# Five-layer leaky tanh recurrence: layer 1's last two targets taken as one, layer 2's last sum formed from two kept sums

**Profiler page.** How to read it: one execution, slowest core, us unless ns; L and a number is a source line. 1 busy time by engine, 2 the same in 40 slices (tenths; PEclk the granted TensorE clock), 3 DMA queues, 4 the chain that set the end, 5 groups by cost and what they waited for, 6 DMA issues and landing times.

```text
span 878.7 us, 11070 instructions
## 1 busy us (share of the span) xinstructions
PE 863.3 (98%) x4055; PEld 409.2 (47%) x4055; DVE 677.3 (77%) x745; ACT 724.6 (82%) x1000; POOL 6.8 (1%) x20
## 2 busy tenths in 40 slices
PE   6999999999999999999999999999999999999997
PEld 4544444444445444444445444444444544444444
DVE  6597778778797777777887778778778787777885
ACT  4479989898787988989787898989878798898983
POOL 3000000000000000000000000000000000000000
PEclk9799999999999999999999999999999999999998
DMA  3000000000000000000000000000000000000000
GB/s 129 1 1 1 1 1 1 1 25 1 1 1 12 1 1 1 1 1 24 1 1 1 13 1 0 1 1 1 1 1 0 5 9 1 1 1 1 1 1 13
DMA packets 6365, 5.63 MB, mean 6 GB/s; under 512 B 412, under 2 KB 6312, under 8 KB 6312
## 3 DMA queue, kind: packets, MB, share of 16 engines
q1 hardware_dynamic: 6144, 4.92, 1.8%
q10 hardware_dynamic: 168, 0.01, 0.0%
HBM read 3.88 MB, written 1.05 MB: 6 GB/s over the span
## 4 chain that ended last, share of the span: by engine, by line
PE 95%; DVE 3%; ACT 1%; DMA 1%; issue 0%; SPq 0%
PE ps L183 92%; PE ps L365 1%; ACT tgt L456 1%; DVE t_lo L592 1%; DMA x_rows<-in_r_x_dram 1%; PE ps L276 1%; PE ps L285 1%; DVE t_hi L590 0%; PE ps L316 0%; DVE row_max L495 0%; DVE tgt L586 0%; DVE t_lo L516 0%; DVE g L620 0%; ACT u_sb L409 0%; DVE row_up L501 0%
## 5 line engine op out<-in xcount | busy, mean ns | idle before, releaser
L456 ACT ACTIVATE tgt<-ps,bias,back 128x512 f32<-128x512 f32 x624 | 468.8, 774 | 109.7 <-PE ps L183 108.6
L592 DVE SCALAR_TENSOR_TENSOR t_lo<-tgt,t_hi 128x1024 f16<-128x1024 f32 x312 | 382.2, 1225 | 164.2 <-ACT t_hi L467 156.7
L183 PE MATMUL ps<-t_lo,w_hi 128*128 128x512 f16 x1264 | 480.2, 380 | 0.8 <-DVE t_lo L592 0.7
L183 PE MATMUL ps<-t_hi,w_hi 128*128 128x512 f16 x1264 | 480.2, 380 | 0.0
L183 PE MATMUL ps<-t_hi,w_lo 128*128 128x512 f16 x1264 | 480.0, 380 | 0.0
L183 PEld LDWEIGHTS ps<-t_lo,w_hi 128*128 128x128 f16 x1264 | 124.0, 98 | 151.0 <-DVE t_lo L592 1.7
L183 PEld LDWEIGHTS ps<-t_hi,w_lo 128*128 128x128 f16 x1264 | 123.7, 98 | 150.0 <-issue 1.1
L183 PEld LDWEIGHTS ps<-t_hi,w_hi 128*128 128x128 f16 x1264 | 123.7, 98 | 147.7 <-issue 0.8
L590 DVE TENSOR_SCALAR t_hi<-tgt 128x1024 f16<-128x1024 f32 x217 | 149.0, 687 | 5.7 <-ACT tgt L456 5.3
L456 ACT ACTIVATE tgt<-u_sb,bias 128x512 f32<-128x512 f32 x206 | 136.2, 710 | 0.1
L609 DVE SCALAR_TENSOR_TENSOR g<-tgt,g 128x1024 f32<-128x1024 f32 x99 | 120.6, 1218 | 1.3 <-ACT tgt L456 1.3
(11 more groups left out here) (68 smaller groups left out, 134.6 us busy)
## 6 DMA issues: line engine op xcount, KB each, us to landing
x_rows<-in_r_x_dram SPq DMA_DIRECT2D x4, 512.0 KB, 3.4
w_rows<-in_L_rec_Ws_dram SPq DMA_DIRECT2D x5, 256.0 KB, 5.6
out_dram<-y_sb SPq DMA_DIRECT2D x4, 256.0 KB, 2.2
w_in_rows<-in_L_rec_W_in_dram SPq DMA_DIRECT2D x1, 256.0 KB, 4.3
head_rows<-in_L_rec_W_head_dram SPq DMA_DIRECT2D x1, 128.0 KB, 5.6
b_head_all<-in_L_rec_b_head_dram SPq DMA_DIRECT2D x1, 64.0 KB, 5.2
w_scale<-in_L_rec_scales_dram ACTq DMA_DIRECT2D x1, 2.5 KB, 3.3
bias_rows<-in_L_rec_b_in_dram ACTq DMA_DIRECT2D x1, 1.0 KB
```

Of the source, the lines that this page charges most:

```text
L183: last = nc.tensor.matmul(out, w[:, k, cols], v[:, k, :], start=(start and k == 0 and i == 0), stop=(k == HB - 1 and i == len(ops) - 1), s ...
L456: nc.scalar.activation(tgt[l][:, parity, o, :], source, ACT.Tanh, bias=bias[:, 1 + l, o:o + 1], scale=scale).then_inc(tanh_done[l], 1)
L592: nc.vector.scalar_tensor_tensor(out=t_lo[l][:, parity], in0=t, scalar=T_UP[w], in1=t_hi[l][:, parity], op0=ALU.mult, op1=ALU.subtract).th ...
```

**Old kernel.**

| what | before |
|---|---|
| median of three runs | 881.0 us |
| the profiled execution's own time / its span | 880.46 / 878.7 us |
| TensorE busy, mean granted clock | 863.3 us (98%), 0.991 |
| ScalarE busy | 724.6 us (82%) |
| VectorE busy | 677.3 us (77%) |
| share of TensorE on the chain that ended last | 95% |
| one tanh of 128x512 from PSUM / from u_sb | 774 / 710 ns |
| one fold, PSUM to PSUM, 128x1024 on ScalarE | 1008 ns |
| one high part of layer 1 on ScalarE, 128x1024 | 1046 ns |
| one low part on VectorE, 128x1024 | 1225 ns |

**Reference program.**

```python
x_emb = x @ W_in.T + b_in                    # x: 2048 x 256
Wsc = Ws * scales[:, None, None]             # five matrices, 256 x 256
h0 = zeros((5, 2048, 256))
def step(h, _):
    pre = concatenate([x_emb[None], h[:-1]], axis=0)
    tgt = tanh(einsum('lbi,loi->lbo', pre, Wsc) + bs[:, None, :])
    return 0.5 * h + 0.5 * tgt, None
h_final, _ = scan(step, h0, None, length=30)
return h_final[-1] @ W_head.T + b_head       # 2048 x 128
```

**Patch.** The ramp factors of waves 24 and 25 are 1 - 2^-25 and 1 - 2^-26, and are both taken as that of wave 24. Layer 1 then has 25 waves in a chunk. Layer 2's sum of wave 25 is z(24) + 2 (z(24) - z(23)) = 3 z(24) - 2 z(23): ScalarE keeps -2 z(23) in SBUF (z2_old) after the tanh of wave 23, and VectorE forms the sum (z2_again) from PSUM and z2_old; ScalarE takes its tanh from there. Layer 1's first target of every chunk is now made straight from u in PSUM, each half as soon as it is there, and u is copied to SBUF after that. Semaphore counts of layer 1 and of layer 2's products go by 25 a chunk.

```diff
...
+    WAVES1 = WAVES - 1
     TOTAL = NCH * WAVES
+    TOTAL1 = NCH * WAVES1
...
+    AGAIN_NEW, AGAIN_OLD = 3.0, -2.0
...
+        z2_old = sb("z2_old", [P, HB, CH])
+        z2_again = sb("z2_again", [P, HB, CH])
...
@@ product_u @@
                         last = passes_of_half(ps[:, SETUP_BANK + o, :], w_hi[:, 1], w_lo[:, 1], t0_hi, t0_lo, o, k, True)
-                last.then_inc(u_mm, 1)
+                    last.then_inc(u_mm, 1)
...
@@ TensorE, layer @@
-                w, parity = n % WAVES, n % 2
-                pe.wait_ge(split_done[l - 1], n + 1)
+                w = n % WAVES
+                m = n // WAVES * WAVES1 + w if l == 2 else n
+                parity = m % 2
+                pe.wait_ge(split_done[l - 1], m + 1)
                 if w in FOLD:
                     pe.wait_ge(folded[l], folds_until(n))
+                if l == 2 and w == WAVES1 - 1:
+                    pe.wait_ge(z2_kept, n // WAVES + 1)
+                if l == 2 and w == 0 and n > 0:
+                    pe.wait_ge(z2_made, n // WAVES)
...
-                    if 0 <= n < TOTAL:
+                    if 0 <= n < TOTAL and not (l == 2 and i == WAVES1):
                         layer(l, n)
...
@@ ScalarE @@
             def keep_u(c):
-                act.wait_ge(u_mm, c + 1)
+                act.wait_ge(tanh_done[1], HB * (WAVES1 * c + 1))
...
             def layer(l, n):
...
+                again = l == 2 and w == WAVES1
+                if again:
+                    act.wait_ge(z2_made, c + 1)
+                for o in range(HB):
+                    if l == 1 and w == 0:
+                        act.wait_ge(u_mm, HB * c + o + 1)
+                    elif l == 2 and not again:
+                        act.wait_ge(mm_done[2], HB * (c * WAVES1 + w) + o + 1)
+                    elif l > 2:
                         act.wait_ge(mm_done[l], HB * n + o + 1)
...
-                        source = ps[:, SETUP_BANK + o, :] if n == 0 else u_sb[:, o, :]
-                        scale = u_back_half[:, o:o + 1] if n == 0 else RAMP[w]
+                        source = ps[:, SETUP_BANK + o, :] if w == 0 else u_sb[:, o, :]
+                        scale = u_back_half[:, o:o + 1] if w == 0 else RAMP[w]
                     else:
-                        source = ps[:, Z_BANK[l] + o, :]
+                        source = z2_again[:, o, :] if again else ps[:, Z_BANK[l] + o, :]
...
+                if l == 2 and w == WAVES1 - 2:
+                    act.wait_ge(tanh_done[2], HB * (n + 1))
+                    if c > 0:
+                        act.wait_ge(z2_made, c)
+                    nc.scalar.mul(flat(z2_old[:]), flat(ps[:, Z_BANK[2]:Z_BANK[2] + HB, :]),
+                                  AGAIN_OLD).then_inc(z2_kept, 1)
...
-                    if 0 <= n < TOTAL:
+                    if 0 <= n < TOTAL and not (l == 1 and i == WAVES1):
                         layer(l, n)
-                    if l == 2 and s >= START_UP and i > 0 and s < TOTAL:
+                    if l == 1 and i == 0 and s < TOTAL:
+                        keep_u(c)
+                    if l == 2 and s >= START_UP and 0 < i < WAVES1 and s < TOTAL:
                         high_part(s)
-                if s == 0:
-                    keep_u(0)
...
-                    elif i == WAVES - 1:
-                        act.wait_ge(tanh_done[1], HB * WAVES * (c + 1))
-                        keep_u(c + 1)
...
@@ VectorE @@
+            def last_sum(c):
+                dve.wait_ge(tanh_done[2], HB * (c * WAVES + WAVES1))
+                dve.wait_ge(z2_kept, c + 1)
+                if c > 0:
+                    dve.wait_ge(tanh_done[2], HB * c * WAVES)
+                nc.vector.scalar_tensor_tensor(out=z2_again[:], in0=ps[:, Z_BANK[2]:Z_BANK[2] + HB, :],
+                                               scalar=AGAIN_NEW, in1=z2_old[:], op0=ALU.mult, op1=ALU.add
+                                               ).then_inc(z2_made, 1)
...
-                    if not 0 <= n < TOTAL:
+                    if not 0 <= n < TOTAL or l == 1 and i == WAVES1:
                         continue
...
+                    if l == 2 and n % WAVES == WAVES1 - 1:
+                        last_sum(c)
```

More of the change, by code:

```diff
@@ L27, in leaky_tanh_stack @@
     HALF = 0.5
+    AGAIN_NEW, AGAIN_OLD = 3.0, -2.0
     SUM_UP = [2.0 ** (w - WAVES + 1) for w in range(WAVES)]
     RAMP = [1.0 - 2.0 ** -(w + 1) for w in range(WAVES)]
+    assert all(1.0 - r <= 2.0 ** -25 for r in RAMP[WAVES1 - 1:])
     TOP = 15
@@ L164, in leaky_tanh_stack @@
         tanh_done = [None] + [sem(f"tanh_done{l}") for l in range(1, L)]
+        z2_kept = sem("z2_kept")
+        z2_made = sem("z2_made")
         folded = {l: sem(f"folded{l}") for l in range(2, L)}
@@ L434, in _ @@
             nc.scalar.copy(flat(head_hi[:]), ps[:, HEADT_BANK, 0:HB * OUT]).then_inc(head_hi_done, 1)
-            act.wait_ge(u_mm, 1)
             act.wait_ge(u_back_done, 2)
@@ L443, in layer @@
             def layer(l, n):
-                w, parity = n % WAVES, n % 2
-                for o in range(HB):
-                    if l > 1:
+                c, w = n // WAVES, n % WAVES
+                m = c * WAVES1 + w if l == 1 else n
+                parity = m % 2
+                again = l == 2 and w == WAVES1
+                if again:
+                    act.wait_ge(z2_made, c + 1)
+                for o in range(HB):
+                    if l == 1 and w == 0:
[3 more added lines that the diff above has]
+                    elif l > 2:
                         act.wait_ge(mm_done[l], HB * n + o + 1)
-                    if o == 0 and n >= 2:
-                        act.wait_ge(sum_done if l == LAST else split_done[l], n - 1)
+                    if o == 0 and m >= 2:
+                        act.wait_ge(sum_done if l == LAST else split_done[l], m - 1)
                     if l == 1:
-                        source = ps[:, SETUP_BANK + o, :] if n == 0 else u_sb[:, o, :]
-                        scale = u_back_half[:, o:o + 1] if n == 0 else RAMP[w]
+                        source = ps[:, SETUP_BANK + o, :] if w == 0 else u_sb[:, o, :]
+                        scale = u_back_half[:, o:o + 1] if w == 0 else RAMP[w]
                     else:
-                        source = ps[:, Z_BANK[l] + o, :]
+                        source = z2_again[:, o, :] if again else ps[:, Z_BANK[l] + o, :]
                         scale = back[:, POWER[w] - LEAST, l, o:o + 1]
@@ L461, in layer @@
                     nc.scalar.mul(z, z, FOLD[w + 1]).then_inc(folded[l], 1)
-            def high_part(n):
[L464 to L467, removed]
+                if l == 2 and w == WAVES1 - 2:
[4 more added lines that the diff above has]
+                                  AGAIN_OLD).then_inc(z2_kept, 1)
+            def high_part(n):
+                m = n // WAVES * WAVES1 + n % WAVES
+                act.wait_ge(tanh_done[1], HB * (m + 1))
+                if m >= 2:
+                    act.wait_ge(mm_done[2], HB * (m - 1))
+                nc.scalar.mul(flat(t_hi[1][:, m % 2]), flat(tgt[1][:, m % 2]), T_UP[n % WAVES]).then_inc(hi_part[1], 1)
             for s in range(TOTAL + LAST - 1):
@@ L577, in split @@
             def split(l, n, high_here):
-                w, parity = n % WAVES, n % 2
+                w = n % WAVES
+                m = n // WAVES * WAVES1 + w if l == 1 else n
+                parity = m % 2
                 t = tgt[l][:, parity]
-                dve.wait_ge(tanh_done[l], HB * (n + 1))
-                if n >= 2:
-                    dve.wait_ge(mm_done[l + 1], HB * (n - 1))
+                dve.wait_ge(tanh_done[l], HB * (m + 1))
+                if m >= 2:
+                    dve.wait_ge(mm_done[l + 1], HB * (m - 1))
                 if w == 0:
@@ L590, in split @@
                     nc.vector.tensor_scalar(t_hi[l][:, parity], t, T_UP[w], None, ALU.mult).then_inc(hi_part[l], 1)
-                dve.wait_ge(hi_part[l], n + 1)
+                dve.wait_ge(hi_part[l], m + 1)
                 nc.vector.scalar_tensor_tensor(out=t_lo[l][:, parity], in0=t, scalar=T_UP[w], in1=t_hi[l][:, parity],
                                                op0=ALU.mult, op1=ALU.subtract).then_inc(split_done[l], 1)
+            def last_sum(c):
[6 more added lines that the diff above has]
+                                               ).then_inc(z2_made, 1)
             def add_target(n):
```

**Outcome.** Faster: a run takes 1.4% less time than it did.

The kernel after took 868.07 us, the median of four runs (866.77 to 869.52), against 881.0 us before: a ratio of 0.986, 95% interval 0.9844 to 0.9877. Its profiled execution took 866.77 us, with a span of 865.0 us. The four runs lie in two groups: 866.8 and 867.0 us, with a mean granted clock of 0.994 and 0.995, and 869.1 and 869.5 us, at 0.992.

The account below looks back on a forecast made before the run. TensorE was taken to set the time where the change acts. 881.0 us less 10.4 for removed products and 0.7 at the start gave 869.9, with a few tenths for new waits 870.1 us, range 869.0 to 872.3.

Parts of the forecast that it names:

- The main cause: Layer 2 on TensorE: one product of twelve matmuls, 2.59 us, removed in each of four chunks, 10.4 us, all on the path.
- The boundary: Chunk boundaries: the next chunk's first target, its tanh ahead of u's copy, is ready at 231.0 us, 1.5 us to spare.
- the counter case: Four boundaries: TensorE idles over 3 us at each, its granted clock falls, about 884 us; slower was given 0.02.
- The formed sum: Layer 2's last sum per chunk: 1.2 us on VectorE, kept sum about 1.0 us on ScalarE, both within margin.
- The start: Kernel start, before the shared columns: releasing the tanh by halves takes about 0.7 us off TensorE's 2.8 us wait.
- The rival: Chunk boundaries, set up after the result: each gave more than 2.59 us, the clock plays no part; no chance given.

**Why the prediction was right in the steady part and missed the start.**

The prediction gave 870.1 us with a range of 869.0 to 872.3, from 10.4 us for the removed products of layer 2, 0.7 us for the earlier start and a few tenths of new waits taken off again; the median was 868.07 us. Of the 12.9 us measured, 10.3 are the removed products. The other 2.6 us came at the start, where the forecast had 0.7.

**The main cause, right.** TensorE issues a layer product in 2.59 us and has hardly a gap in the steady part (one wait of 0.4 us, in both kernels), so each of the four removed products of layer 2 shortened the kernel by its full length. The unbroken stretch from the first layer product's end to the start of the tail is 829.95 us before and 819.64 us after: 10.3 us. With the early start of the first chunk taken back and the rest of the change kept, the kernel took 870.75 us beside 880.75, 10.0 us less. This is the larger part of the measured 12.9 us, and it is shown.

**The boundary, right.** The step said that the next chunk's first target would be ready 1.5 us ahead of TensorE because its tanh no longer stands behind the copy of u; the counter case was that TensorE would idle for over 3 us at the boundaries, with 884 us. In the trace the low part was ready at 227.25 us and was wanted at 228.54, 1.3 us to spare, with no wait. With the old order put back at the later chunks, TensorE waited at all three boundaries, 0.61 us lost at each, and the kernel took 871.05 us beside 869.69. The steady part was then 1.9 us longer: the reordering is what made room for the whole gain.

**The formed sum, right.** Layer 2's last sum of a chunk took 1.22 us on VectorE, and keeping the sum that it is formed from took 1.02 us on ScalarE. Neither reached TensorE: its total wait for low parts stayed at 0.7 us, and the few tenths that the forecast added for new waits did not show.

**The start, mis-sized: the step that failed.** The prediction took the shortened wait for u's copy as the whole effect there, 0.7 us, with the work behind it as long as before. It put the effect of the clock there at nothing, without a reason. That work is not of fixed length. Behind the wait TensorE's granted clock is at the 1.2 GHz level for a while, 10.2 us in the profile before and 3.4 us in that after, so that 24 column matmuls took 5.25 us in the one and 2.81 in the other, and the first layer product 4.94 and 4.31. The shortened wait itself was sized about right: the columns began 0.7 us earlier. But the start of the kernel after came out 3.8 us shorter in its profile, 3.1 of them behind the wait; against the median it is 12.9 - 10.3 = 2.6 us.

**Most of that excess does not belong to the change.** The kernel after, unchanged, took 869.69 us in four further runs, which the forecast range holds, with the same steady part (819.61 us) and a start 3.2 us longer, 0.6 us shorter than that of the kernel before. Of its eight runs two lie near 866.9 us and six between 869.1 and 869.8; the kernel before has such runs too, in one set three of seven at 877.5 to 878.1 us where the others take 880.7 to 881.2. In the first comparison two of the four runs after were of the short kind and none of those before. Over all sets the short kind is two of eight after and six of thirty before, so this was the luck of a short set. Upper group against upper group the change gives about 11.3 us, lower against lower about 11.0. With the wait filled in both kernels by matmuls whose result is not used, the difference was 10.8 us, between starts that were still unlike. What the early start itself gives is about 1.1 us: 870.75 with it taken back against 869.69, and 880.75 against 879.68 with it alone in the kernel before. The first compares sets from two chips, on which the kernel before took 880.75 and 880.66 us; the second lies within its interval of no change. The rival, that the boundaries gave more than one product each, is refuted by the steady parts and by the kernel with the start taken back.

**Where the long start comes from.** About half of the 3.2 us is the half-clock stretch behind the wait, 6.8 us long instead of 3.4. The other half is ahead of u: the product of the two input matrices took 3.44 against 1.98 us for the same eight matmuls, all but one of which lasted 634 ns where all but one of the short start lasted 379 or 380, the durations of a matmul at half and at full clock. So both halves are TensorE's clock.

**Left open.** What decides when the clock rises in a run, when it falls and how long it stays low was not isolated. A long wait of TensorE right ahead of the fall is not needed: with the wait filled in the kernel before, the clock fell for 3.4 us all the same, and with it filled in the kernel after it did not fall.

**What to carry to other kernels.**

Where one engine runs almost without a gap, work taken from it is worth its issue time in full, as long as the next thing that it wants is checked at the new, earlier moment; the reorder that makes it ready (read PSUM first, copy later) may be a condition of the gain. And when a change moves a wait in the start-up, price what follows at both clock levels and widen the range by the difference: here 2 to 3 us that depend on the run. Two short sets of runs of the same kernel differed by 1.6 us in their medians, more than the side effect under study.

**What the runs showed of the hardware.**

The clock fell without a long idle stretch of TensorE ahead of it. In the kernel before with its wait filled, TensorE waited 0.2 us and then ran 24 fp32 matmuls of one column in 2.8 us; the first layer product behind them started at the half-clock pace (0.43 us from start to start, later 0.216). It does not do so always: with the wait filled in the kernel after, the same matmuls took 2.83 us and the granted clock stayed at 1.00 from 25 to 34 us. Waits of 0.45 us at the boundaries left the clock at full.

By the Trainium skill (TensorE: Matmul & The Clock Gate, "What's actually happening"), the clock has a 1.2 and a 2.4 GHz level, follows how busy TensorE was of late, and changes at moments that are not tied to the kernel's start, so that the same kernel starts differently from run to run. The traces agree with it on the levels, granted shares of 0.50 and 1.00, and on the differing starts, the same program at 866.8 or 869.7 us with the first rise at 8.95 or 12.29 us. That the moments are free of the kernel's start fits this but is not shown. Its table names idleness as what lowers the clock; here it also fell behind 2.8 us of one-column matmuls in which the profile has TensorE busy, and the measurement decides.

In both kernels the chain has 132.10 us for 612 matmuls of 512 columns in a row, 216 ns from one start to the next, with a weight load of 98 ns for each. The Trainium skill (TensorE: Matmul & The Clock Gate, "Back-to-back issue gap") gives N/2.4 + 2.5 ns at full clock for matmuls of N columns taken by themselves, by which 512 columns take an estimated 216 ns, and says that streams with weight loads come down to about 131 ns. The first figure holds here and the second doesn't.

A short wait costs TensorE more than the profile's figure for it. At the boundaries with the old order the wait reads 0.45 us, counted from the end of the last matmul's 0.38 us, while the next matmul started 0.61 us later than at the usual pace of 0.216 us.
